# Graph network on one core: three of four edge passes over shortened edge lists that are made on the chip

**Trace summary.** One profiled execution on the slowest core, in us unless ns is written; L12 is line 12 of the kernel. 1 busy time (PEld: TensorE's weight loads), 2 busy tenths in 40 slices (PEclk: granted clock), 3 DMA queues, 4 the chain that ended last, 5 costly groups with the idle time before them and its releaser, 6 DMA issues. The chain is left out here.

```text
span 10859.7 us, 145950 instructions
## 1 busy us (share of the span) xinstructions
PE 7201.4 (66%) x28197; PEld 5285.6 (49%) x28198; DVE 5974.4 (55%) x15855; ACT 1848.3 (17%) x4308; POOL 7878.2 (73%) x8330
## 2 busy tenths in 40 slices
PE   6777777756666666566666665666666656666665
PEld 4666666634444444355555554444444434444443
DVE  6777777774444444567777775333333334444444
ACT  1333333333333333211111110000000000000000
POOL 3777777737777777677777775777777767777776
PEclk8888888865555555577887876555555555555555
DMA  5555555543333333333333332222222222222222
GB/s 179 143 142 142 142 142 142 143 124 86 92 92 93 92 92 93 81 86 92 92 91 92 92 92 59 60 63 63 63 62 63 63 53 66 66 66 65 66 66 64
DMA packets 850715, 995.95 MB, mean 92 GB/s; under 512 B 371213, under 2 KB 609591, under 8 KB 850377
## 3 DMA queue, kind: packets, MB, share of 16 engines
q0 software_dynamic: 292864, 654.84, 22.7%
q1 hardware_dynamic: 490872, 305.98, 10.2%
q10 hardware_dynamic: 66640, 32.13, 1.0%
HBM read 899.80 MB, written 59.78 MB: 88 GB/s over the span
## 5 line engine op out<-in xcount | busy, mean ns | idle before, releaser
L405 POOL DMA_INDIRECT c_rows<-rows,idx x3328 | 3143.7, 945 | 1099.5 <-issue 954.5
L1158 PE MATMUL bank<-c_onehot,c_rows 128*128 128x128 f32 x6656 | 2608.5, 496 | 1485.5 <-DMA c_rows<-rows,idx 1327.2
L1120 DVE TENSOR_TENSOR acc<-acc,bank 128x128 f32 x4992 | 1440.3, 289 | 3517.0 <-PE bank L1158 3012.6
L1158 PEld LDWEIGHTS bank<-c_onehot,c_rows 128*128 128x128 f32 x6656 | 1663.5, 311 | 2438.0 <-DMA c_rows<-rows,idx 1880.7
L405 POOL DMA_INDIRECT w_rows<-rows,idx x1664 | 1569.8, 943 | 666.3 <-issue 504.7
L405 POOL DMA_INDIRECT kv<-kv_rows,idx x1664 | 1573.2, 945 | 655.5 <-issue 497.2
L405 POOL DMA_INDIRECT m_rows<-rows,idx x1664 | 1579.6, 949 | 533.9 <-issue 488.5
L1158 PE MATMUL bank<-w_onehot,w_scaled 128*128 128x128 f32 x3328 | 1290.8, 499 | 786.1 <-ACT w_scaled L1134 742.6
L1158 PEld LDWEIGHTS bank<-w_onehot,w_scaled 128*128 128x128 f32 x3328 | 831.2, 311 | 1250.2 <-ACT w_scaled L1134 1198.4
L1134 ACT ACTIVATE w_scaled<-w_rows,w_weight 128x128 f32<-128x128 f32 x1664 | 666.5, 401 | 1376.4 <-DMA w_rows<-rows,idx 981.1
L1257 PE MATMUL bank<-ident,m_rows 128*128 128x128 f32 x1664 | 457.4, 325 | 632.5 <-DMA m_rows<-rows,idx 624.0
(11 more groups left out here) (209 smaller groups left out, 6795.8 us busy)
## 6 DMA issues: line engine op xcount, KB each, us to landing
rel_wide<-rel_flat SPq DMA_DIRECT2D x208, 256.0 KB
w_a<-in_attr SPq DMA_DIRECT2D x208, 256.0 KB
m_resets<-start_pos SPq DMA_DIRECT2D x208, 256.0 KB
c_rows<-rows,idx POOLq DMA_INDIRECT x3328, 2.5
kv<-kv_rows,idx POOLq DMA_INDIRECT x1664, 2.8
w_rows<-rows,idx POOLq DMA_INDIRECT x1664, 2.5
m_rows<-rows,idx POOLq DMA_INDIRECT x1664, 3.1
idx<-in_src_tiles SPq DMA_DIRECT2D x1040, 4.0 KB
```

Of the source, the lines that this page charges most:

```text
L405: pool.indirect_dma_start(ring[:, slot, :], None, table, bass.IndirectOffsetOnAxis(ap=mem.idx[:, slot:slot + 1], axis=0)).then_inc(mem.gat ...
L1120: nc.vector.tensor_tensor(window, window, mem.bank[bank][:, k % 4 * P:(k % 4 + 1) * P], ALU.add).then_inc(added, 1)
L1158: nc.tensor.matmul(mem.bank[bank][:, k % 4 * P:(k % 4 + 1) * P], source, onehot[:, m % 2, k, :], start=True, stop=True).then_inc(sums_read ...
```

**Old kernel.**

| what | value |
|---|---|
| time, median of 3 | 10878.96 us |
| time of the profiled execution | 10861.47 us |
| its span | 10859.7 us |
| PE busy | 7201.4 us (66%) |
| DVE busy | 5974.4 us (55%) |
| ACT busy | 1848.3 us (17%) |
| POOL busy | 7878.2 us (73%) |
| DMA | 995.95 MB, mean 92 GB/s |

**Reference program.**

```python
_loop = jnp.arange(12500, dtype=jnp.int32)
src = jnp.concatenate([_s, _d, _loop]); dst = jnp.concatenate([_d, _s, _loop])
_o = jnp.argsort(dst, stable=True); src = src[_o]; dst = dst[_o]
...
x = layernorm(x + attention(x, src, dst))               # 8 heads, softmax over a node's edges
# weighted sum
scale = edge_filter.sum(1) * weight.sum(1)
x = layernorm(x + segment_sum(x[src] * scale, dst))
# maximum of differences
max_diff = segment_max(x[dst] - x[src], dst)
x = layernorm(x + relu(concatenate([x, max_diff], 1) @ W + b))
# two graph convolutions; these add one more loop per node themselves
norm = dinv[row] * dinv[col]
h = relu(segment_sum((x @ W1)[row] * norm, col) + b1)
x = layernorm(x + segment_sum((h @ W2)[row] * norm, col) + b2)
```

**Change tried.** The last three passes (minimum and both convolutions) read lists without the nodes' own loops: 197 batches in place of 208. The lists are made during the weighted pass, in 72 extra steps, one after each of 72 batches, written out as straight code (`Shorten`): 128 rows of 1,661 edges, one per partition; an element is moved left by the number of loops before it in its row, in 7 steps of 1, 2, 4, ... 64; each row is padded to 1,576. A flag `short_ok` is set if the result fits; if not, the three passes run over the full list, with the pairs behind the batches. The pairs start at iteration 3 in place of 6 in the short lists. The stage puts the loops back: the maximum is taken with 0, the convolutions add a node's own row twice. In all passes the semaphores of the gathers are allocated per pass, and the accumulator and the attention's denominators are separate buffers.

```diff
+ROW = -(-E // P)
+ROOM = 1576
+SHORT_BATCHES = ROOM // 8
+SHORT_START = 3
+SHORT_DONE = 7
+SHORT_CHECKED = -(-(SHORT_BATCHES - SHORT_DONE) // 4)
+SHIFT_BITS = 7
+PAD = 1 << 14
...
+class EdgeList:
+    def __init__(self, batches, src_tiles, start_pos, rel, rel_end, base, pair_start, pair_done, loops):
+        self.batches, self.tiles = batches, 8 * batches
+        self.src_tiles, self.start_pos = src_tiles, start_pos
+        self.rel, self.rel_end, self.base = rel, rel_end, base
+        self.pair_start, self.pair_done, self.loops = pair_start, pair_done, loops
...
+    full, start = early.batches // 4, early.pair_start
+    alone = start + 2 + extras // 4
+    with engine.If(load_flag(nc, flag, engine_type, 0)):
+        peeled(early, 0, 4, True, start, True)
+        loop(early, 1, start, True)
+        peeled(early, 4 * start, 4 * alone, True, start, True, 4 * start + 8)
+        loop(early, alone, full, True, start, True)
+        peeled(early, 4 * full, 4 * (start + PAIRS) + last_step, True, start, True)
     with engine.Else():
-        pipeline(engine, BATCHES, edge_lag, 4, edges)
-        peeled(0, 8, False, 0)
-        loop(2, PAIRS, False, 0)
-        peeled(4 * PAIRS, 4 * PAIRS + last_step, False, 0)
+        pipeline(engine, late.batches, edge_lag, 4, lambda s, i, m, on: edges(late, s, i, m, on))
+        peeled(late, 0, 8, False, 0, False)
+        loop(late, 2, PAIRS, False, 0)
+        peeled(late, 4 * PAIRS, 4 * PAIRS + last_step, False, 0, False)
...
-            done = 8 * (4 * c + PAIR_DONE) if early else TILES
+            done = 8 * (4 * c + ls.pair_done) if overlapped else ls.tiles
             if isinstance(done, int):
-                done = min(done, TILES)
+                done = min(done, ls.tiles)
...
-            nc.vector.tensor_tensor(self.preT[:, :], self.ps_turned, self.sumsT[:, :], ALU.subtract).then_inc(self.pre_ready, 1)
+            if ls.loops:
+                nc.vector.tensor_tensor(self.preT[:, :], self.ps_turned, self.sumsT[:, :], ALU.subtract).then_inc(self.pre_ready, 1)
+            else:
+                nc.vector.tensor_tensor(self.diffT[:, :], self.ps_turned, self.sumsT[:, :], ALU.subtract).then_inc(self.diff_ready, 1)
+                dve.wait_ge(self.diff_ready, c + 1)
+                nc.vector.tensor_scalar(self.preT[:, :], self.diffT[:, :], 0.0, None, ALU.max).then_inc(self.pre_ready, 1)
...
-                nc.vector.tensor_tensor(r, self.ps_turned, self.y_in[:, :], ALU.add).then_inc(self.partial, 1)
+                own = 1.0 if ls.loops else 2.0
+                nc.vector.scalar_tensor_tensor(r, self.y_in[:, :], own, self.ps_turned, ALU.mult, ALU.add).then_inc(self.partial, 1)
...
+class Shorten:
+    FIRST, SECOND, MARKS = 16, 49, 55
+    steps = 72
...
+    def sync(self, u):
+        sp, mem = self.nc.sync, self.mem
+        by_tile = lambda ap: ap.rearrange("p (j e) -> p j e", e=P)
+        if u == 0:
+            sp.dma_start(self.m[:, :], self.src_tiles).then_inc(self.tiles_loaded, 16)
+            sp.dma_start(self.t[:, 0:ROW], self.dst_rows).then_inc(self.rows_loaded, 16)
+            sp.dma_start(self.x[:, 0:ROW], self.next_rows).then_inc(self.rows_loaded, 16)
+        if u == 1:
+            sp.wait_ge(self.pads_made, 1)
+            sp.dma_start(mem.short_dst[:, 0:P], self.pad_dst[0:1, :]).then_inc(self.pads_stored, 16)
+            sp.dma_start(self.short_dst_tail, self.pad_dst[0:TILES - ROOM + 1, :]).then_inc(self.pads_stored, 16)
+            sp.dma_start(self.short_src_tail, self.pad_src[0:TILES - ROOM, :]).then_inc(self.pads_stored, 16)
+        if u == 11:
+            sp.wait_ge(self.flipped_read, 4)
+            sp.dma_start(self.src_by_tile, by_tile(self.s[:, :])).then_inc(self.src_stored, 16)
+        if u == 12:
+            sp.wait_ge(self.src_stored, 16)
+            sp.dma_start(self.f[:, 0:ROW], self.src_rows).then_inc(self.src_loaded, 16)
+        if u == 44:
+            sp.wait_ge(self.changed, 48)
+            sp.dma_start(self.short_src_rows, self.s[:, 0:ROOM]).then_inc(self.rows_stored, 16)
+            sp.dma_start(self.short_dst_rows, self.b[:, 0:ROOM]).then_inc(self.rows_stored, 16)
+        if u == 45:
+            sp.wait_ge(self.rows_stored, 32)
+            sp.wait_ge(self.pads_stored, 48)
+            for out, edges in zip((self.f, self.t, self.x, self.b), self.tiles_of):
+                sp.dma_start(by_tile(out[:, :]), edges).then_inc(self.lists_loaded, 16)
+        if u == 59:
+            sp.wait_ge(self.marks_ready, 1)
+            sp.dma_start(mem.short_base_row.rearrange("o (j p) -> p j o", p=P), self.base_col[:, :].unsqueeze(2),
+                         allow_slow_non_contiguous=True).then_inc(self.marks_stored, 16)
+            sp.dma_start(mem.short_start_pos.rearrange("o (j p e) -> p (o j) e", p=P, e=P), by_tile(self.starts[:, :])).then_inc(self.marks_stored, 16)
+        if u == 60:
+            sp.wait_ge(self.marks_stored, 32)
+            sp.dma_start(mem.short.base[:, :], mem.short_base_row).then_inc(self.base_loaded, 16)
+        if u == 71:
+            sp.wait_ge(self.flipped_read, 16)
+            sp.dma_start(mem.short_tiles, self.m[:, :]).then_inc(self.idx_stored, 16)
+            sp.wait_ge(self.idx_stored, 16)
...
+    def vector(self, u):
+        nc, mem, dve = self.nc, self.mem, self.nc.vector
+        row, room = slice(0, ROW), slice(0, ROOM)
+        t, x, k, a, b, m, f, s, g = (buf[:, row] for buf in (self.t, self.x, self.k, self.a, self.b, self.m, self.f, self.s, self.g))
+        first_of_row = self.t[:, 0:1].to_broadcast([P, ROW])
+        q = u - self.FIRST
+        if u == 2:
+            dve.wait_ge(self.tiles_loaded, 16)
+            nc.vector.tensor_copy(self.f[:, :], self.m[:, :]).then_inc(self.src_float, 1)
+        if 4 <= u < 8:
+            part = slice(512 * (u - 4), min(512 * (u - 3), TILES))
+            dve.wait_ge(self.flipped_ps, u - 3)
+            nc.vector.tensor_copy(self.s[:, part], self.ps_flip[u % 2][:, 0:part.stop - part.start]).then_inc(self.flipped_read, 1)
+        if q == 0:
+            dve.wait_ge(self.rows_loaded, 32)
+            dve.wait_ge(self.src_loaded, 16)
+            nc.vector.tensor_tensor(k, t, x, ALU.is_equal).then_inc(self.changed, 1)
+            nc.vector.tensor_tensor(b, f, t, ALU.not_equal).then_inc(self.changed, 1)
+        if q == 1:
+            dve.wait_ge(self.changed, 2)
+            nc.vector.scalar_tensor_tensor(b, k, 0.0, b, ALU.is_equal, ALU.mult).then_inc(self.changed, 1)
...
+        if 7 <= q < 7 + 2 * SHIFT_BITS:
+            bit, shift = (q - 7) // 2, 1 << (q - 7) // 2
+            dve.wait_ge(self.changed, 2 * q)
+            if (q - 7) % 2 == 0:
+                nc.vector.tensor_scalar(m, x, 14 + bit, 1, ALU.logical_shift_right, ALU.bitwise_and).then_inc(self.changed, 1)
+                dve.wait_ge(self.changed, 2 * q + 1)
+                nc.vector.tensor_tensor(a, x, m, ALU.mult).then_inc(self.changed, 1)
+            else:
+                nc.vector.tensor_tensor(x, x, a, ALU.subtract).then_inc(self.changed, 1)
+                dve.wait_ge(self.changed, 2 * q + 1)
+                nc.vector.tensor_tensor(self.x[:, 0:ROW - shift], self.x[:, 0:ROW - shift], self.a[:, shift:ROW], ALU.add).then_inc(self.changed, 1)
+        if q == 21:
+            dve.wait_ge(self.changed, 42)
+            nc.vector.tensor_scalar(self.a[:, room], self.x[:, room], PAD - 1, None, ALU.bitwise_and).then_inc(self.changed, 1)
+            nc.vector.tensor_scalar(self.m[:, room], self.x[:, room], 14, None, ALU.logical_shift_right).then_inc(self.changed, 1)
...
+        if v == 3:
+            dve.wait_ge(self.changed, 54)
+            nc.vector.tensor_tensor(tiles(s), tiles(t), first_of_tile, ALU.subtract).then_inc(self.changed, 1)
+            nc.vector.tensor_tensor(tiles(a), tiles(k), first_of_tile, ALU.subtract).then_inc(self.changed, 1)
+        if v == 4:
+            dve.wait_ge(self.changed, 56)
+            nc.vector.scalar_tensor_tensor(self.g[:, :], a, 1.0, m, ALU.add, ALU.mult).then_inc(self.changed, 1)
+            nc.vector.tensor_reduce(self.kept[:, :], a, AX.X, ALU.max).then_inc(self.changed, 1)
+            nc.vector.tensor_copy(self.base_col[:, :].unsqueeze(2), tiles(k)[:, :, 0:1]).then_inc(self.marks_ready, 1)
+            dve.wait_ge(self.changed, 58)
+            nc.vector.tensor_scalar(self.wrong[:, 2:3], self.kept[:, :], float(P), None, ALU.is_ge).then_inc(self.checked, 1)
+        w = u - self.MARKS
+        if 0 <= w < 12:
+            part = slice(512 * (w % 4), min(512 * (w % 4 + 1), TILES))
+            source = self.ps_flip[w % 2][:, 0:part.stop - part.start]
+            dve.wait_ge(self.flipped_ps, 5 + w)
+            if w < 4:
+                nc.vector.tensor_scalar(self.m[:, part], source, -1.0, None, ALU.add).then_inc(self.flipped_read, 1)
+            elif w < 8:
+                nc.vector.tensor_copy(mem.short.rel[:, part], source).then_inc(self.flipped_read, 1)
+            else:
```

(88 more changed lines are left out.)

235 lines of the change are left out of this document (174 added, 61 removed).

**Estimate beforehand.** GpSimd, issuing one indirect gather per tile, was taken to bound the four passes touched; 10879 - 327 (batches left out) + 10 (code, loads, branch) = 10562, say 10,560 us, with a range of 10,530 to 10,615 us.

**Effect.** The kernel now needs 2.6% less time.

| what | value |
|---|---|
| time after, median of 4 | 10590.36 us (10588.61 to 10592.18) |
| time before, runs beside it | 10878.85 us (10864.14 to 10880.95) |
| ratio, 95% interval | 0.9738 (0.9721 to 0.9755) |
| span of the profiled execution | 10590.4 us |

The change makes the kernel 288.5 us faster. The flag came out one: the short passes issue 1,576 gathers each (3,152 for the two convolutions), which is 197 batches of 8. From the page after, part 5, gathers on GpSimd: group | busy, mean ns | idle before, releaser.

A forecast was written before the change was run, and what follows sets the result against it.

The forecast's parts named there:

- Batches left out: Minimum pass and both convolutions: 11 batches fewer in each return their whole time, 33 x 9.9 = 327 us (at most 337).
- Ends of the passes: Short passes: pairs start three iterations earlier, batches end 2.75 earlier, so about three pairs still run behind the last gather.
- List making: Weighted pass: about 125 us of added VectorE operations mostly fit its idle time; 10 us charged in all.
- the ring of gathered rows: Weighted pass: three batches deep, it should absorb overruns of some us in the few steps with three or more operations.
- a charge for code, loads and a branch: List making: straight code, loads the compaction waits for, and a branch on GpSimd add 10 us in all.
- The forecast slower case: Flag zero: 46 pairs in each of three passes run behind 208 batches, adding 856 us, near 11,740 us; slower: 0.04.

**Why the prediction was right, and which of its terms was off.**

The forecast was 10,560 us with a range of 10,530 to 10,615 us; measured were 10590.36 beside 10878.85 before, 288.5 us faster. The main cause is that GpSimd issues 33 batches of gathers fewer: the passes with shorter lists took 320.4 us less. The forecast had three terms.

**Batches left out: 33 at 9.9 us, 327 us.** Right. The prediction held that GpSimd, which issues one indirect gather per tile, sets the pace, so that a batch left out returns its whole time. So it was: a gather takes 0.945 us and the next follows about 0.3 us later, and in the convolutions after the change GpSimd waited longer than that only twice, at their starts, 84.8 us together. Between the traces of before and after, the minimum pass fell from 2085.5 to 1980.6 us and the two convolutions from 4184.4 to 3968.9, 320.4 us together; with the wide operations of the list making cut into four pieces each, they fell by 329.8 us, 9.99 us per batch. With the lists made but the last three passes run over the full list, this gain was gone and the kernel took 10906.16 us, 43.2 us more than the kernel before in runs beside it (10862.93 us).

**Ends of the passes: unchanged.** Right, and only because the pairs of node tiles start earlier too, as the prediction said. From the last gather to the end it took 26.6 us before and 26.0 after. With the pairs starting at iteration 6 as before, the kernel took 10638.71 us and the gain was 224.2 us: the next pass then waits for the pairs that lag behind.

**List making: 10 us.** This was the step that failed, in its mechanism as well as its size: it costs 43 us, by that same run. The prediction priced the operations of the list making as time on VectorE (125 us; the trace has about 105), found that two of them, 4 us, fit into 5.1 us of idle time per batch, let the ring of gathered rows take the rest, and so put them at nothing; the 10 us were a charge for code, loads and a branch, with no row behind it. For VectorE's time that held: with as many wide operations that took one operand from PSUM, and all the other work of the list making still there, the kernel took 10867.34 us beside 10862.93 before. What the prediction left out is that the two engines meet. A wide operation with two tensor operands in SBUF holds up the gather that GpSimd is issuing until it ends (0.81 to 0.82 us from its end to the end of the gather), and GpSimd is the engine with no slack. The gathers of the weighted pass went from a mean of 943 to 970 ns and the longest from 957 to 2577 ns: 52 gathers were held up, by 41.9 us together, of the 45.1 us by which the pass grew. (The rest is not put down to the list making: the attention pass too spans 4.3 us more in that trace, 2083.1 against 2078.8, while the same code for it took 2079.8 us with the lists made but not used.) The ring could not absorb this: it lets GpSimd run ahead of whoever reads the gathered rows, and here GpSimd itself was late.

The measured time still lies in the range because its upper end granted that about half of the 125 us might show. That margin covered the miss; the mechanism did not foresee it.

The kernel before already held a clue. Its one-hot comparison reads its first operand from a copy in PSUM, and no gather of its weighted pass was longer than 957 ns though VectorE ran that comparison, 1.22 us long, in every batch. Most of the new operations read both their operands from SBUF.

The sum with the measured terms is 10878.85 - 329.8 + 43.2 = 10592 us, against 10590.36 measured. That it meets within 2 us is partly chance: the terms come from different runs, and with the 320.4 us of the first two traces the sum would be 10602 us.

**The forecast slower case** (the flag zero, so that the pairs run alone behind full lists) did not occur.

**What to carry to other kernels.**

Before filling the idle time of one engine, ask whether its operands lie where they can hold up the engine that sets the pace: here 89 us of VectorE work in VectorE's own idle time cost GpSimd 43 us, while as much work (94 us) with one operand in PSUM left the kernel 4.4 us above before, which is not clear of noise. Where an operand can't go to PSUM, cutting the operations with two tensor operands into four pieces gave back half (21.9 us of cost were left of 45.1), though VectorE took longer over them. In this kernel, whose passes are bound by issuing gathers, each batch left out returned its issue time in full (9.99 us), as long as the pairs that trail behind the batches were moved up as well.

**What was unexpected in the hardware.**

- A gather can be held up at two points. Beside VectorE operations of 1.86 to 1.89 us with two tensor operands in SBUF it ends 0.81 to 0.82 us after the operation, where a gather that is not held up lasts 0.94 us in all. An operation of that kind that begins when the gather is well past its first 0.12 us does not hold it up: in the trace of the change the gather that began at 2952.42 us lasted 0.94 us though such an operation (L1214, 1.86 us long) began 0.59 us after it.
- Operations with one tensor operand that go from SBUF to SBUF hold up gathers at both points. In the run with one operand from PSUM, the one conversion that was left from SBUF to SBUF (1.02 us) was under way when a gather began; that gather lasted 1.45 us and ended 0.81 us after the conversion. An operation that begins later holds the gather near its end: in the trace of the change this gather ends 0.12 us after the operation.

```profile
2973.49 1.41 POOL L436 DMA_INDIRECT w_rows<-rows,idx  x1 [0.30 <-issue]
...
2973.76 1.02 DVE L1230 TENSOR_SCALAR s_m<-s_x 128x1661 int32<-128x1661 int32 x1
```

- So a gather can wait through two operations in a row, one at each point. This happened three times in the weighted pass of the change; here the gather ends at 3159.97 us, 0.11 us after the second operation:

```profile
3156.93 1.85 DVE L1249 SCALAR_TENSOR_TENSOR s_b<-s_k,s_last_dst,s_m 128x1576 int32<-128x1576 int32 x1
3157.57 2.40 POOL L436 DMA_INDIRECT w_rows<-rows,idx  x1 [0.30 <-issue]
...
3158.82 1.04 DVE L1252 TENSOR_SCALAR s_b<-s_b,s_first 128x1576 int32<-128x1576 int32 x1
```

- A reduction that reads one operand from SBUF holds up nobody (0.94 us for the gather beside it), though it takes longer over as many elements (1.87 us) than the conversion (1.02 us). The Trainium skill, "SBUF — State Buffer", section "Who interferes with whom", says that copies, casts and operations with a scalar can contend with GpSimd when their operands meet certain conditions, and the rows of the conversion and of the operations with a scalar agree.
